# A weight ring of two 1 MB slots cut into four slots of 512 KB, in an RWKV stack on eight cores

## Chip, cores and metric

The kernel runs on all 8 cores of one Trainium2 chip, each with its own slice of the sequences; no core talks to another. The metric is the device time of one execution in microseconds (us), taken on the slowest core.

## What is computed

Two sequences of 8192 positions with 1024 channels go through a pre-norm RWKV stack of four layers (attention by recurrence, then channel mixing) and a last RWKV feed-forward block. Cut to what matters:

```python
for l in range(4):
    h = layernorm(x, ln1_w[l], ln1_b[l]); hh = time_shift(h)
    k  = (h*tmk + hh*(1-tmk)) @ Wk[l].T            # 1024 x 1024
    v  = (h*tmv + hh*(1-tmv)) @ Wv[l].T            # 1024 x 1024
    sr = sigmoid((h*tmr + hh*(1-tmr)) @ Wr[l].T)   # 1024 x 1024
    x = x + (sr * wkv(time_decay[l], time_first[l], k, v)) @ Wo[l].T
    h = layernorm(x, ln2_w[l], ln2_b[l]); hh = time_shift(h)
    kf = square(relu((h*cmk + hh*(1-cmk)) @ Wck[l].T))          # 4096 x 1024
    x = x + sigmoid((h*cmr + hh*(1-cmr)) @ Wcr[l].T) * (kf @ Wcv[l].T)   # Wcv 1024 x 4096
...
x = x + sigmoid(xr @ W_r.T) * (square(relu(xk @ W_k.T)) @ W_v.T)   # last block
```

wkv is a linear recurrence over positions (numerator and denominator, both decayed).

## The kernel before

Each core holds 2240 positions of one sequence in SBUF (`xres`, 128 partitions x 8 channel blocks x 2240) and works on them in five tiles of 448 positions ("tau"). For every layer and every tile it runs through all weights of the layer, so the weights of a layer are read five times. Activations are bf16 with channels on the partitions; a product of one output block of 128 channels adds up 8 (for Wcv 32) matmuls of 128x128 weights by 448 positions in one PSUM bank (`proj_group`, the matmuls are line 385).

Weights come as f32. POOL converts them once, in the order of use, 440 blocks of 8 weight tiles each (`pump`): it loads a block of 512 KB (`wstage`, line 322), casts it to bf16 (`wconv`, line 326) and stores it to a cache in HBM (`wcache`, line 330). This goes on beside the layers until about 3330 us.

From the cache the weights go through a ring in SBUF, `wring`, 2 MB, filled by DMAs of SP's queue (line 348). A layer has 832 weight tiles, in the order Wk, Wv, Wr, Wo (64 each), Wck (256), Wcr (64), Wcv (256); the last block has 192. The ring has two slots of 32 tiles ("quad"). `ws_start` issues the first two quads of a pass; `ws_tile` hands out tiles one by one and notes the product that reads them as the slot's consumer; at the last tile of a quad it issues the quad two places ahead. That transfer waits for the consumers of its slot, for the previous transfer of the slot's queue name, and for the conversion of its four blocks.

All of this is planned in Python: `Builder` appends instructions to one list for each engine, with semaphore waits worked out from the dependencies. An engine runs its own list in order and nothing else paces it; SP's list holds one small load and then the ring transfers.

The order of work of a tile on TensorE: Wk and Wv products; Wr products, while DVE runs the recurrence (the wait for it is entered at DVE line 706); Wo; a layernorm; Wck (its first products wait for DVE's mix, line 573; after the fourth product comes the layernorm of the next tile); Wcr; Wcv. In all stages but Wcv a product reads 8 tiles, so that a quad feeds four products; in Wcv a product reads 32 tiles, a whole quad.

Of the kernel before, what the change touches and what calls it, by code (L numbers as in the profile page):

```python
# [50 lines left out]
def _merge(dst, ev):  # L51
    if ev is None:
        return
    kind, src, val = ev
    key = (kind, src)
    if val > dst.get(key, -1):
        dst[key] = val
# [128 lines left out]
def build_program(n_layers=NLAYERS, with_prep=True, with_ffn=True,  # L186
# [13 lines left out]
    wc_h = nc.dram_tensor("wcache", [NBLK, 128, 1024], BF16,  # L200
                          kind="Internal").ap()

    es = ExitStack()
    with es:
        def sb(name, shape, dt):
            return es.enter_context(nc.sbuf_tensor(name, shape, dt))
# [13 lines left out]
        wring = sb("wring", [128, 8, 1024], BF16)  # L220
# [12 lines left out]
        bld = Builder(nc, es)  # L233
# [55 lines left out]
        for l in range(n_layers):  # L289
            e1 = bld.op("act", lambda q, l=l: q.activation(  # L290
                lam[:, l, :], cvec[:, cv_idx(l, "td"), :], AF.Exp),
                deps=[ev_cv])
# [4 lines left out]
                deps=[ev_cv])  # L297
# [13 lines left out]
        conv = {"g": 0, "conv_ev": [None, None], "wb_ev": [None] * NBLK}  # L311

        def pump(n):
            for _ in range(n):
                g = conv["g"]
                if g >= NGRP:
                    return
                conv["g"] += 1
                s = g % 2
                deps = [conv["conv_ev"][s]] if conv["conv_ev"][s] else []  # L320
                ev_ld = bld.dma("wst%d" % s, "gps", lambda q, g=g, s=s:
                                q.dma_start(wstage[:, s, :], w_h[g]),  # L322
                                deps=deps)
                wb_prev = conv["wb_ev"][g - 2] if g >= 2 else None
                cdeps = [ev_ld] + ([wb_prev] if wb_prev else [])
                ev_cvt = bld.op("gps", lambda q, s=s: q.tensor_copy(  # L326
                    wconv[:, s, :], wstage[:, s, :]), deps=cdeps)
                conv["conv_ev"][s] = ev_cvt
                ev_wb = bld.dma("wcv%d" % s, "gps", lambda q, g=g, s=s:
                                q.dma_start(wc_h[g], wconv[:, s, :]),  # L330
                                deps=[ev_cvt])
                conv["wb_ev"][g] = ev_wb

        wst = {"pos": 0, "end": 0, "issued": 0,
               "slot_consumers": [{} for _ in range(2)], "dma_ev": {}}

        def ws_issue_pair(qd):
            while any(conv["wb_ev"][4 * qd + j] is None for j in range(4)):
                pump(6)
            slot = wst["issued"] % 2  # L340
            wst["issued"] += 1
            deps = [(k[0], k[1], v)
                    for k, v in wst["slot_consumers"][slot].items()]
            wst["slot_consumers"][slot] = {}
            for j in range(4):
                deps.append(conv["wb_ev"][4 * qd + j])
            ev = bld.dma("wr%d" % slot, "sp", lambda q, qd=qd, slot=slot:
                         q.dma_start(
                             wring[:, 4 * slot:4 * slot + 4, :],
                             wc_h[4 * qd:4 * qd + 4].transpose([1, 0, 2])),  # L350
                         deps=deps)
            wst["dma_ev"][qd] = (ev, slot)

        def ws_start(tile_base, ntiles):
            wst["pos"] = tile_base
            wst["end"] = tile_base + ntiles
            p0 = tile_base // 32
            for k in range(2):
                if (p0 + k) * 32 < wst["end"]:
                    ws_issue_pair(p0 + k)  # L360

        def ws_tile(consumer_ev):
            t = wst["pos"]
            wst["pos"] += 1
            qd, ti = t // 32, t % 32
            ev, slot = wst["dma_ev"][qd]
            _merge(wst["slot_consumers"][slot], consumer_ev)
            if ti == 31:
                nb = qd + 2
                if nb * 32 < wst["end"]:  # L370
                    ws_issue_pair(nb)
            ap = wring[:, 4 * slot + ti // 8, (ti % 8) * 128:
                       (ti % 8) * 128 + 128]
            return ap, ev

        def proj_group(moving_fn, nacc, bank, bank_deps, extra_deps=()):
            ev_future = ("e", "pe", bld.cnt["pe"] + 1)
            tiles = [ws_tile(ev_future) for _ in range(nacc)]
            deps = list(bank_deps) + [d for _, d in tiles] + \
                list(extra_deps)  # L380

            def go(q):
                last = None
                for j, (ap, _) in enumerate(tiles):
                    last = q.matmul(banks.t[bank][:, 0:ts], ap, moving_fn(j),  # L385
                                    start=(j == 0), stop=(j == nacc - 1))
                return last
            ev = bld.op("pe", go, deps=deps)
            assert ev == ev_future
            banks.wrote(bank, ev)  # L390
            return ev
# [511 lines left out]
        for l in range(n_layers):  # L903
            e0 = bld.op("dve", lambda q: q.memset(snst[:], 0.0),
                        deps=R_state.wr_deps())
# [3 lines left out]
                        deps=R_bcol.wr_deps() + R_bcol.rd_deps())  # L909
            R_bcol.did_write(e2)  # L910
            for tau in range(ntau):
                ws_start(l * TILES_PER_LAYER, TILES_PER_LAYER)
                if not interleave:
                    if "attn" in dbg_parts:
                        ln_site(tau, 0, "h", cv_idx(l, "ln1_w"),
                                cv_idx(l, "ln1_b"))
                        mixes([(XK0, cv_idx(l, "tmk")),
                               (XV0, cv_idx(l, "tmv")),
                               (XR0, cv_idx(l, "tmr"))])
                        attn_tau(l, tau)  # L920
                    if "cm" in dbg_parts:
                        if "attn" not in dbg_parts:
                            ws_start(l * TILES_PER_LAYER + 256,
                                     TILES_PER_LAYER - 256)
                        ctx2 = ln_front(tau)
                        cm_tau(l, tau, ctx2, None)
                    continue
                ctx2 = attn_tau(l, tau)
                if tau < ntau - 1:
                    nxt = {"l": l, "tau": tau + 1, "newlayer": False}  # L930
                elif l < n_layers - 1:
                    nxt = {"l": l + 1, "tau": 0, "newlayer": True}
                else:
                    nxt = None
                cm_tau(l, tau, ctx2, nxt)

        if with_ffn:
            e2 = bld.op("dve", lambda q: q.memset(bcol2[:, 2:3, :], 0.0),
                        deps=R_bcol.wr_deps() + R_bcol.rd_deps())
            R_bcol.did_write(e2)  # L940
            for tau in range(ntau):
                ws_start(NLAYERS * TILES_PER_LAYER, FFN_TILES)
                ffn_tau(tau)
# [108 lines left out]
```

How the kernel before makes its waits and increments, by code:

```python
            def body(q):  # L142
                for kind, waits, fn, qsem in items:
                    for sem, val in waits:
                        q.wait_ge(sem, val)
                    if kind == "op":
                        fn(q).then_inc(osem, 1)
                    elif kind == "dma":
                        fn(q).then_inc(qsem, 16)
```

## Time and profile before

| | us |
|---|---|
| runs of the kernel before | 6456.35 and 6749.67, median 6603.01 |
| the profiled execution, its own time | 6456.78 |
| its span on the slowest core (core 3) | 6454.6 |
| spans of the eight cores | 6411.8 to 6454.6 |
| TensorE busy in the span | 4028.6 (62 %) |
| VectorE (DVE) busy | 2721.5 (42 %) |
| ScalarE (ACT) busy | 2093.2 (32 %) |
| GpSimd (POOL) busy | 1007.0 (16 %) |

Engine names: PE is TensorE (PEld its weight loads), DVE VectorE, ACT ScalarE, POOL GpSimd, SP the engine that issues the ring's transfers. "A <- B: x, n, m" in a list of waits means that A stood idle for x us in n waits until B was done, the longest of m us. L385 is line 385 of the kernel. The times of the trace are counted from the start of the span. Layer 0 runs from about 362 to 1914 us (its first tile to 769 us), layer 1 to 3347 us, layers 2 and 3 to 6035 us, the last block to the end.

### The profile page before, as it was taken

The page shows a single profiled execution, that of the slowest core. Times are in us where ns is not written, and L with a number is a line of the kernel's source. Part 1 is how long each engine was busy: PE and PEld are TensorE (multiplying, and loading weights), DVE is VectorE, ACT ScalarE, POOL GpSimd, SP SyncE. Part 2 cuts the span into 40 slices and gives each one's busy share as a digit, 9 for nine tenths or more (in the row PEclk, how much of TensorE's full clock was granted, in tenths as well). Part 3 has the DMA queues.
Part 4 walks back from the last instruction along what each step waited for, and adds up shares of the span by engine and source line. Part 5 has one row for each costly group of instructions (what it writes and reads, how often), then busy time and mean ns, then how long its engine had stood idle before and what let it go on. Part 6 is the DMA issues. An engine that isn't in the chain of part 4 may idle for free.

```text
span 6454.6 us, 61242 instructions; the slowest of 8 cores (6411.8 to 6454.6 us)
## 1 busy us (share of the span) xinstructions
PE 4028.6 (62%) x18700; PEld 1907.8 (30%) x18700; DVE 2721.5 (42%) x3884; ACT 2093.2 (32%) x3283; POOL 1007.0 (16%) x1332
## 2 busy tenths in 40 slices
PE   2245447667584856658484775956748668477455
PEld 0022223233242323323242332423324234233222
DVE  3453144343525434343534435434354343542544
ACT  3323032423233242423334333342333424333121
POOL 2332222222323222232221000000000000000000
PEclk6567778788796978878796887978879788788777
DMA  5345546566574756656572432423324233143233
GB/s 172 122 154 179 178 154 222 177 202 196 172 228 161 236 166 204 195 188 209 168 236 90 127 102 78 150 66 118 111 65 150 79 104 127 58 142 120 85 124 100
DMA packets 401659, 954.47 MB, mean 148 GB/s; under 512 B 23136, under 2 KB 33584, under 8 KB 401344
## 3 DMA queue, kind: packets, MB, share of 16 engines
q1 hardware_dynamic: 290544, 576.95, 28.6%
q0 software_dynamic: 100400, 355.26, 16.5%
q10 hardware_dynamic: 10400, 18.35, 0.8%
q8 instruction: 162, 2.65, 0.2%
q14 instruction: 153, 1.25, 0.1%
HBM read 825.95 MB, written 124.52 MB: 147 GB/s over the span
## 4 chain that ended last, share of the span: by engine, by line
PE 34%; DMA 29%; DVE 15%; POOL 7%; ACT 7%; issue 7%; DVEq 0%; ACTq 0%; POOLq 0%; SPq 0%
PE bank L385 30%; DMA wstage<-wsrc 23%; DMA wring<-wcache 6%; POOL wconv L326 5%; PE bank L431 3%; DVE bpool L573 2%; DVE sdf L651 2%; POOL wcache L330 2%; DVE snf L641 2%; DVE snf L501 1%; ACT h L540 1%; DVE snf L496 1%; ACT sdf L682 1%; DVE sdf L676 1%; ACT srf L696 1%
## 5 line engine op out<-in xcount | busy, mean ns | idle before, releaser
L385 PE MATMUL bank<-bpool,wring 128*128 128x448 bf16 x12480 | 2534.0, 364 | 949.9 <-DVE bpool L573 648.7
L385 PEld LDWEIGHTS bank<-bpool,wring 128*128 128x128 bf16 x12480 | 1235.5, 100 | 2271.2 <-issue 1238.0
L326 POOL CAST wconv<-wstage 128x1024 bf16<-128x1024 f32 x440 | 528.8, 1202 | 2171.3 <-DMA wstage<-wsrc 2171.3
L385 PE MATMUL bank<-rwkv,wring 128*128 128x448 bf16 x1280 | 286.8, 392 | 786.1 <-DVE rwkv L706 786.1
L573 DVE SCALAR_TENSOR_TENSOR bpool<-dsq,cvb,h 128x448 bf16<-128x448 bf16 x880 | 629.5, 720 | 90.1 <-DVE bpool L573 4.6
L948 POOL DMA_DIRECT2D out<-xres x5 | 4.3, 853 | 3008.3 <-issue 2649.1
L806 DVE TENSOR_TENSOR sdf<-rwkv,bank 128x448 f32<-128x448 bf16 x160 | 99.3, 621 | 873.8 <-PE bank L385 873.8
L431 PE MATMUL bank<-bpool,ones 128*1 128x448 bf16 x440 | 173.0, 574 | 442.4 <-ACT bpool L415 336.1
L549 DVE COPY bcol<-h 128x8 bf16<-128x8 bf16 x45 | 8.6, 192 | 973.9 <-ACT h L540 973.3
L385 PEld LDWEIGHTS bank<-rwkv,wring 128*128 128x128 bf16 x1280 | 135.2, 107 | 937.7 <-issue 845.2
L595 ACT ACT_TABLE_LOAD x19 | 24.4, 1283 | 1139.6 <-PE bank L385 1139.6
L682 ACT ACTIVATE sdf<-sdf 128x448 f32<-128x448 f32 x160 | 92.3, 577 | 870.3 <-DVE sdf L676 856.3
L501 DVE TENSOR_TENSOR snf<-snf,bank 128x448 f32<-128x448 f32 x440 | 273.4, 621 | 88.4 <-PE bank L478 47.3
L496 DVE TENSOR_TENSOR snf<-xres,bank 128x448 f32<-128x448 f32 x440 | 270.5, 615 | 82.8 <-PE bank L473 82.8
L540 ACT ACTIVATE h<-snf,cvs 128x448 bf16<-128x448 f32 x320 | 212.4, 748 | 282.6 <-DVE h L527 282.6
L330 POOL DMA_DIRECT2D wcache<-wconv x440 | 240.4, 546 | 259.8 <-POOL wconv L326 237.0
L385 PE MATMUL bank<-srf,wring 128*128 128x448 bf16 x1280 | 277.7, 361 | 0.0
L385 PE MATMUL bank<-ekf,wring 128*128 128x448 bf16 x1280 | 268.3, 352 | 0.0
L385 PE MATMUL bank<-ekvf,wring 128*128 128x448 bf16 x1280 | 268.3, 352 | 0.0
L473 PE MATMUL bank<-rows,onesr 1*128 1x448 f32 x110 | 100.3, 1013 | 237.6 <-ACT rows L463 237.6
L322 POOL DMA_DIRECT2D wstage<-wsrc x440 | 237.1, 539 | 0.4 <-issue 0.4
L760 ACT ACTIVATE bpool<-bank 128x448 bf16<-128x448 f32 x160 | 87.1, 544 | 443.6 <-PE bank L385 443.6
(81 smaller groups left out, 4032.8 us busy)
## 6 DMA issues: line engine op xcount, KB each, us to landing
wring<-wcache SPq DMA_DIRECT2D x550, 1024.0 KB, 5.9
wstage<-wsrc POOLq DMA_DIRECT2D x440, 512.0 KB, 5.0
wcache<-wconv POOLq DMA_DIRECT2D x440, 256.0 KB, 2.5
xres<-x ACTq DMA_DIRECT2D x5, 1792.0 KB, 26.5
snf<-x ACTq DMA_DIRECT2D x5, 1792.0 KB, 10.2
out<-xres POOLq DMA_DIRECT2D x5, 1792.0 KB, 7.5
cvs<-cvec SPq DMA_DIRECT2D x1, 192.0 KB, 2.7
```

The lines of the kernel that those rows point to most:

```text
L322: q.dma_start(wstage[:, s, :], w_h[g]),
L326: ev_cvt = bld.op("gps", lambda q, s=s: q.tensor_copy(wconv[:, s, :], wstage[:, s, :]), deps=cdeps)
L330: q.dma_start(wc_h[g], wconv[:, s, :]),
L385: last = q.matmul(banks.t[bank][:, 0:ts], ap, moving_fn(j), start=(j == 0), stop=(j == nacc - 1))
L431: last = q.matmul(banks.t[bank][0:1, 0:ts], ones1[:], mv, start=(c == 0), stop=(c == NCH - 1))
L496: e1 = bld.op("dve", lambda q, c=c, ba=ba: q.tensor_tensor(u[:, c, :], xt[:, c, :], banks.t[ba][:, 0:ts], ALU.mult), deps=udeps + [ctx["e_ ...
L501: e2 = bld.op("dve", lambda q, c=c, bb=bb: q.tensor_tensor(u[:, c, :], u[:, c, :], banks.t[bb][:, 0:ts], ALU.add), deps=[e1, ctx["e_bcb"]])
L540: e3 = bld.op("act", lambda q, c=c: q.activation(h[:, c, 1:ts + 1], u[:, c, :], AF.Identity, bias=cvec[:, bvec, c:c + 1], scale=cvec[:, wv ...
L573: q.scalar_tensor_tensor(bp(base, c), dsq[:, c, :], cvb[:, row, c:c + 1], h[:, c, 0:ts], ALU.mult, ALU.add),
L641: q.tensor_tensor_scan(snf[:, p, 1:ts + 1], lam_b, ekvf[:, p, :], snst[:, p:p + 1], ALU.mult, ALU.add),
L651: q.tensor_tensor_scan(sdf[:, p, 1:ts + 1], lam_b, ekf[:, p, :], sdst[:, p:p + 1], ALU.mult, ALU.add), deps=[e_sn])
L682: e_l1 = bld.op("act", lambda q, p=p: q.activation(sdf[:, p, 0:ts], sdf[:, p, 0:ts], AF.Ln), deps=R_sd.rd_deps() + R_sd.wr_deps())
```

## The change

The ring keeps its 2 MB, and now has four slots of 16 tiles (512 KB, two converted blocks). `ws_start` issues two of these; `ws_tile` issues the one two places ahead at the first tile of each, no longer at the last. There are four queue names (wr0 to wr3) in place of two, and 1100 transfers in place of 550. A line is added above, so that line 385 is 386 after the change and 348 is 349.

```diff
-               "slot_consumers": [{} for _ in range(2)], "dma_ev": {}}
-
-        def ws_issue_pair(qd):
-            while any(conv["wb_ev"][4 * qd + j] is None for j in range(4)):
+               "slot_consumers": [{} for _ in range(4)], "dma_ev": {}}
+
+        def ws_issue_pair(bp_):
+            while conv["wb_ev"][2 * bp_] is None or \
+                    conv["wb_ev"][2 * bp_ + 1] is None:
                 pump(6)
-            slot = wst["issued"] % 2
+            slot = wst["issued"] % 4
...
-            for j in range(4):
-                deps.append(conv["wb_ev"][4 * qd + j])
-            ev = bld.dma("wr%d" % slot, "sp", lambda q, qd=qd, slot=slot:
+            deps.append(conv["wb_ev"][2 * bp_])
+            deps.append(conv["wb_ev"][2 * bp_ + 1])
+            ev = bld.dma("wr%d" % slot, "sp", lambda q, bp_=bp_, slot=slot:
                          q.dma_start(
-                             wring[:, 4 * slot:4 * slot + 4, :],
-                             wc_h[4 * qd:4 * qd + 4].transpose([1, 0, 2])),
+                             wring[:, 2 * slot:2 * slot + 2, :],
+                             wc_h[2 * bp_:2 * bp_ + 2].transpose([1, 0, 2])),
                          deps=deps)
...
-            p0 = tile_base // 32
+            p0 = tile_base // 16
             for k in range(2):
-                if (p0 + k) * 32 < wst["end"]:
+                if (p0 + k) * 16 < wst["end"]:
                     ws_issue_pair(p0 + k)
...
-            qd, ti = t // 32, t % 32
-            ev, slot = wst["dma_ev"][qd]
+            bp_, ti = t // 16, t % 16
+            ev, slot = wst["dma_ev"][bp_]
             _merge(wst["slot_consumers"][slot], consumer_ev)
-            if ti == 31:
-                nb = qd + 2
-                if nb * 32 < wst["end"]:
+            if ti == 0:
+                nb = bp_ + 2
+                if nb * 16 < wst["end"]:
                     ws_issue_pair(nb)
-            ap = wring[:, 4 * slot + ti // 8, (ti % 8) * 128:
+            ap = wring[:, 2 * slot + ti // 8, (ti % 8) * 128:
                        (ti % 8) * 128 + 128]
```

What stands on SP at the end of Wcv of layer 0's first tile and the beginning of the next tile, before (sem_pe is TensorE's count of finished products, q_wcv0 and q_wcv1 the stores of converted blocks, q_wr0 and so on the ring transfers of a slot):

```order
L348 DMA wring<-wcache 128x4x1024 [waits sem_pe,q_wcv0,q_wcv1,q_wr1]
L348 DMA wring<-wcache 128x4x1024 [waits sem_pe,q_wcv0,q_wcv1,q_wr0]
L348 DMA wring<-wcache 128x4x1024 [waits sem_pe,q_wcv0,q_wcv1,q_wr1]
L348 DMA wring<-wcache 128x4x1024 [waits sem_pe,q_wr0]
L348 DMA wring<-wcache 128x4x1024 [waits sem_pe,q_wr1]
```

And after the change, at the same place:

```order
L349 DMA wring<-wcache 128x2x1024 [waits q_wcv0,q_wcv1,q_wr1]
L349 DMA wring<-wcache 128x2x1024 [waits sem_pe,q_wcv0,q_wcv1,q_wr2]
L349 DMA wring<-wcache 128x2x1024 [waits q_wcv0,q_wcv1,q_wr3]
L349 DMA wring<-wcache 128x2x1024 [waits sem_pe,q_wr0]
L349 DMA wring<-wcache 128x2x1024 [waits q_wr1]
L349 DMA wring<-wcache 128x2x1024 [waits sem_pe,q_wr2]
L349 DMA wring<-wcache 128x2x1024 [waits q_wr3]
```

Each row has become two. The second of two rows has no sem_pe here: in Wcv both halves wait for the same product, and the first row has waited for it already. No row waits for anything but its slot and its conversion.

What stands on TensorE at the last two Wcr products and the first two Wcv products of that tile, before:

```order
L385 MATMUL bank5<-bpool,wring 128x448 [waits sem_act,sem_pe]
L385 MATMUL bank5<-bpool,wring 128x448 x7
L385 MATMUL bank4<-bpool,wring 128x448 [waits sem_act,sem_pe]
L385 MATMUL bank4<-bpool,wring 128x448 x7
L385 MATMUL bank1<-bpool,wring 128x448 [waits sem_act,sem_pe,q_wr0]
L385 MATMUL bank1<-bpool,wring 128x448 x7
L385 MATMUL bank1<-srf,wring 128x448 x8
L385 MATMUL bank1<-ekf,wring 128x448 x8
L385 MATMUL bank1<-ekvf,wring 128x448 x8
L385 MATMUL bank0<-bpool,wring 128x448 [waits sem_act,sem_pe,q_wr1]
```

And after the change:

```order
L386 MATMUL bank5<-bpool,wring 128x448 [waits sem_act,sem_pe,q_wr3]
L386 MATMUL bank5<-bpool,wring 128x448 x7
L386 MATMUL bank4<-bpool,wring 128x448 [waits sem_act,sem_pe]
L386 MATMUL bank4<-bpool,wring 128x448 x7
L386 MATMUL bank1<-bpool,wring 128x448 [waits sem_act,sem_pe,q_wr0,q_wr1]
L386 MATMUL bank1<-bpool,wring 128x448 x7
L386 MATMUL bank1<-srf,wring 128x448 x8
L386 MATMUL bank1<-ekf,wring 128x448 x8
L386 MATMUL bank1<-ekvf,wring 128x448 x8
L386 MATMUL bank0<-bpool,wring 128x448 [waits sem_act,sem_pe,q_wr2,q_wr3]
```

The order of the products is the same. In Wcr every second product now waits for a ring transfer, before it was every fourth; in Wcv every product waits for two transfers, before for one.

## Rows read from the trace of the kernel before

**Rows 1.** Waits of TensorE, whole span: us in total, times, longest us.

```profile
PE bank L385 <- DVE rwkv L706: 786.1, 20, 40.8
...
PE bank L385 <- DMA wring<-wcache: 291.4, 167, 20.2
```

**Rows 2.** Same view: 362 to 769, 769 to 3347, 3347 to 6035, 6035 to 6455 us.

```profile
PE bank L385 <- DMA wring<-wcache: 121.6, 15, 20.2
PE bank L385 <- DMA wring<-wcache: 148.6, 123, 3.5
PE bank L385 <- DMA wring<-wcache: 15.3, 24, 1.4
PE bank L385 <- DMA wring<-wcache: 5.9, 5, 1.8
```

**Rows 3.** Ring transfers issued in 769 to 3347 and 3347 to 6035 us: landing times.

```profile
DMA to landing us min/median/max: 5.1/7.1/9.9
DMA to landing us min/median/max: 5.0/5.3/7.5
```

**Rows 4.** Stretches: us, busy of PE, PEld, DVE, ACT, POOL, granted clock, DMA share, GB/s.

```profile
769.00:3347.00 2578.00, 1676.47 (x7850) 793.38 (x7847) 1084.12 (x1499) 852.98 (x1386) 731.87 (x966) 0.82 0.60 194
3347.00:6035.00 2688.00, 1821.70 (x8722) 883.47 (x8720) 1157.58 (x1672) 943.95 (x1533) 31.16 (x35) 0.82 0.34 107
```

**Rows 5.** Timeline of TensorE, 2938 to 3009 us: start, us, what, [idle before].

```profile
2938.19 14.95 PE L385 MATMUL bank<-bpool,wring 128*128 128x448 bf16 x64
2956.57 13.95 PE L385 MATMUL bank<-bpool,wring 128*128 128x448 bf16 x64 [3.43 <-DMA wring<-wcache]
2973.20 13.95 PE L385 MATMUL bank<-bpool,wring 128*128 128x448 bf16 x64 [2.68 <-DMA wring<-wcache]
2988.64 12.27 PE L385 MATMUL bank<-bpool,wring 128*128 128x448 bf16 x64 [1.50 <-DMA wring<-wcache]
3001.94 6.21 PE L385 MATMUL bank<-bpool,wring 128*128 128x448 bf16 x32 [1.03 <-DMA wring<-wcache]
```

**Rows 6.** Waits of TensorE in Wk and Wv: 769.08 to 798.06, 3062.9 to 3090.61 us.

```profile
PE bank L385 <- DMA wring<-wcache: 3.3, 2, 1.7
PE bank L385 <- DMA wring<-wcache: 4.3, 3, 2.1
```

**Rows 7.** Waits of TensorE in Wck and Wcr: 908.92 to 999.14, 3202.58 to 3291.6 us.

```profile
PE bank L385 <- DMA wring<-wcache: 6.2, 4, 2.0
PE bank L385 <- DMA wring<-wcache: 6.1, 4, 2.1
```

**Rows 8.** Waits of TensorE in Wr: 798.47 to 850.52, 3091.02 to 3144.3 us.

```profile
PE bank L385 <- DMA wring<-wcache: 2.3, 2, 1.3
PE bank L385 <- DMA wring<-wcache: 1.4, 1, 1.4
```

**Rows 9.** Waits of TensorE in Wcv: 999.55 to 1056.15, 3292.01 to 3347.1 us.

```profile
PE bank L385 <- DMA wring<-wcache: 7.0, 6, 2.2
PE bank L385 <- DMA wring<-wcache: 5.7, 6, 2.3
```

**Rows 10.** Groups, Wcv of the first tile, 596 to 769 us: busy, mean, idle, releaser.

```profile
L326 POOL CAST wconv<-wstage 128x1024 bf16<-128x1024 f32 x25 | 26.4, 1057 | 106.7 <-DMA wstage<-wsrc 106.7
L385 PE MATMUL bank<-bpool,wring 128*128 128x448 bf16 x67 | 22.6, 507 | 108.9 <-DMA wring<-wcache 108.9
```

**Rows 11.** Ring transfers issued at 2947.2 and at 2953.3 us.

```profile
L348 SPq DMA_DIRECT2D wring<-wcache x1: 359/359/359, 2947.2 to 2947.2; - x1
...
DMA to landing us min/median/max: 9.2/9.2/9.2
L348 SPq DMA_DIRECT2D wring<-wcache x1: 360/360/360, 2953.3 to 2953.3; - x1
...
DMA to landing us min/median/max: 6.9/6.9/6.9
```

**Rows 12.** The page, part 6: DMA issues, KB each, median us to landing.

```profile
wstage<-wsrc POOLq DMA_DIRECT2D x440, 512.0 KB, 5.0
```

More of the change, by code:

```diff
@@ L344, in ws_issue_pair @@
             wst["slot_consumers"][slot] = {}
-            for j in range(4):
-                deps.append(conv["wb_ev"][4 * qd + j])
-            ev = bld.dma("wr%d" % slot, "sp", lambda q, qd=qd, slot=slot:
+            deps.append(conv["wb_ev"][2 * bp_])
+            deps.append(conv["wb_ev"][2 * bp_ + 1])
+            ev = bld.dma("wr%d" % slot, "sp", lambda q, bp_=bp_, slot=slot:
                          q.dma_start(
-                             wring[:, 4 * slot:4 * slot + 4, :],
-                             wc_h[4 * qd:4 * qd + 4].transpose([1, 0, 2])),
+                             wring[:, 2 * slot:2 * slot + 2, :],
+                             wc_h[2 * bp_:2 * bp_ + 2].transpose([1, 0, 2])),
                          deps=deps)
-            wst["dma_ev"][qd] = (ev, slot)
+            wst["dma_ev"][bp_] = (ev, slot)
         def ws_start(tile_base, ntiles):
```

## The prediction

> **What bounds the kernel now.** I read the list of waits of TensorE first, because TensorE has the longest chain of work. Two entries matter here [rows 1]. TensorE idles 786.1 us before the Wo product, where DVE still works on the recurrence; the change does not touch that. And it idles 291.4 us, in 167 waits, for weight tiles that the ring has not got yet. That second entry is what the change is about, so the question is where it lies. The same list cut into four stretches [rows 2] says: 121.6 us in the first sequence tile of layer 0, 148.6 us in the other nine tiles of layers 0 and 1, only 15.3 us in the ten tiles of layers 2 and 3, 5.9 us in the last block.
>
> The reason for that split stands in the landing times [rows 3]: a 1 MB ring transfer lands 7.1 us after its issue (median) up to 3347 us, and 5.3 us after it later. In the first stretch POOL converts weights and the DMA engines move 194 GB/s, later 107 GB/s [rows 4]. TensorE needs 12.27 us for 64 products and 6.21 us for 32 as the rows print them [rows 5], so (12.27 - 6.21) / 32 = 0.189 us per product and 6.05 us per 32 tiles. Before the change, the transfer of a quad (32 tiles) starts when the quad two places ahead of it is consumed, so it has exactly one quad's time, 6.05 us, to land. 5.3 us fits, 7.1 us does not.
>
> **The change part by part.** Ring and bytes stay the same; 550 transfers of 1 MB become 1100 of 512 KB. A half (16 tiles) is issued when the half four places ahead of it is consumed. The new test at the first tile of a half looks like a shorter lookahead (two halves), but it acts only while the program is written out: SP's queue holds nothing but ring transfers after the first one, and its rows wait for slots alone, so on the chip SP always runs four halves ahead.
>
> *Stages of 8-tile products (Wk, Wv, Wr, Wo, Wck, Wcr and the last block).* A half now has three halves' time, 3 x 3.03 = 9.1 us, for 512 KB, where a quad had 6.05 us for 1 MB. Even a half that took the whole 7.1 us of a quad would be in time. These waits should go. I sum them stage by stage over the nine tiles of 769 to 3347 us: Wk and Wv 26.9 us in 24 waits (first and last of the nine: 3.3 and 4.3 [rows 6]); Wck and Wcr 54.6 us in 38 (6.2 and 6.1 [rows 7]). After 3347 us it is 7.2 us in 12 waits of the 15.3 [rows 2], and 5.9 us in 5 in the last block. Together 94.6 us in 79 waits. The waits in Wr (10.8 us over the nine tiles, 2.3 and 1.4 in the first and last [rows 8]) give nothing, because Wr is followed by the long wait for DVE, 786.1 / 20 = 39 us a tile, which starts at Wv and not at Wr [rows 1]. Wo has no ring wait: the ring fills in that pause.
>
> The profile counts a gap from the modelled end of the last product, 6.21 - 32 x 0.189 = 0.15 us after the next one could have started. So each removed wait is worth 0.15 us more: 79 x 0.15 = 12 us. And after waits of 3.43 and 2.68 us the next 64 products took 13.95 us instead of 12.27, while after 1.50 us they did not [rows 5]; I count five such places in these stages, 5 x 1.7 = 8 us. Sum of the gain: 94.6 + 12 + 8 = 115 us.
>
> *Wcv (32-tile products).* Here one product reads two halves. Both slots come free at the same moment, when the product two places ahead ends, and the next product waits for both transfers. That is the old rule: 1 MB in one product's time. The nine tiles' 56.2 us in 50 waits (7.0 and 5.7 in first and last [rows 9]) stay. Bounds: the second issue costs SP 0.36 us [rows 11]; if the pair landed later by that, and as landing minus product time is shared between two products, 0.18 us x 72 products = 13 us is lost. If the early first half helped, all 56.2 could go. The nearest row is that transfers of one queue overlap in flight: one issued at 2947.2 landed at 2956.4, the next, issued at 2953.3, at 2960.2 [rows 11], 3.8 us later for 1 MB, though each took 6.9 us or more. Then the packets set the time, not the count of transfers. I take 0.
>
> *First tile of layer 0.* Its 108.9 us of waits in Wcv are for conversion: POOL's casts idled 106.7 us in that window for their own loads [rows 10]. Halves need two converted blocks rather than four, but a Wcv product needs both halves. At the end one half instead of a quad has still to land, 0 to 3 us. I take 0, and nothing for the earlier stages of this tile, which conversion overtakes.
>
> *What is given back.* TensorE in the first ten tiles finishes some 100 us sooner, conversion does not, so about 100 / 269 = 0.4 tile of layer 2 (2688 / 10 = 269 us a tile [rows 4]) now runs beside conversion. A contended tile takes 2578 / 9 = 286 us, 17 us more than a free one, of which about 6 to 7 us remain in Wcv and some on DVE: 0.4 x 10 = 4 us. The tighter ring traffic will leave a few waits: I put 5 % of the gain, 5 us.
>
> Sum: 115 - 9 = 106 us off the span of 6454.6 us, 6348.6 us; the execution's own time is 2.2 us longer than its span, so 6351 us against 6456.8 us, 1.6 % less. The median shown for before, 6603 us, is the mean of 6456 and 6750; my number belongs beside the 6456 us.
>
> **The rivals.**
> 1. *Wcv gains too.* Each tile would enter Wcv with four landed halves, and the first half of each pair would land while the second is in flight. Price: 56.2 us, 5.3 us after 3347 us, and 60 x 0.15 = 9 us for the pitch: 70 us more, 6281 us. For it: a contended tile is 17 us longer than a free one, so there is up to 9 x 17 = 158 us to get. Against it: the wait needs both halves, and their bytes are the same.
> 2. *The waits move.* Ring at full pace is 1.048 MB / 6.05 us = 173 GB/s; conversion's load and store bring the stretch to 194 GB/s with the ring at its present mean pace of 26 x 1.048 MB / 286 us = 95 GB/s, so about 99 GB/s are conversion's. Together 272 GB/s in the dense stages, and the best seen is 1.048 MB in 3.8 us, 276 GB/s [rows 11]. If this ceiling bites, transfers lengthen as they queue, and half the gain returns in Wck and Wv: 6351 + 53 = 6404 us.
> 3. *Slower: halves pay the fixed part of a transfer twice.* The place is Wcv. The nearest row for 512 KB, on POOL's queue, lands in 5.0 us, hardly less than 1 MB on SP's [rows 12, 3]. If two halves landed one after the other in 10.0 us, each Wcv product would be 10.0 - 6.05 = 3.95 us late: 160 products x 3.95 = 632 us, less the 61 us already there, 6351 + 571 = 6920 us. It decides from the point where two halves together need more than 6.05 us in the free tiles, 0.75 us over the 5.3 us now. Against it are the overlapping transfers [rows 11]. The Trainium skill's page "DMA: Bandwidth & Descriptors" (Rules for kernel authors) speaks for it: it wants at least 1 MiB per transfer, and its fit (Anatomy of one DMA) of 2.0 us plus bytes over 436 GB/s gives, as an estimate, 3.2 us for a half and 6.4 us for two in a row, by which Wcv would be 160 x (6.4 - 6.05) = 56 us late, about as much as now. The trace's overlap row speaks against adding them.
> That the change does nothing (SP paced by the new two-half test) I give no chance, for the reason in SP's rows.
>
> **How the numbers follow.** Forecast as worked out: 0.60. Rival 1: 0.16. Rival 2: 0.18. Rival 3: 0.06. Two per cent is about what a measurement of this kernel can tell from no change: 129 us, below 6328 us. Faster by over 2 %: most of rival 1 (0.15) and a sixth of the forecast's own spread (0.10), 0.25. Slower by over 2 %: rival 3, 0.06. Within: 0.69. The range reaches to rival 1's price at the low end, 6280, and past rival 2's 6404, with Wcv's 13 us and a gain that shrinks by 30 us more, to 6450 at the high end.
>
> **What would show it.** Right: the ring entry of TensorE's waits falls from 291 to about 190 us, of which 109 in the first tile; almost none in Wk, Wv, Wck, Wcr; about 6 us a tile in Wcv up to 3300 us. Rival 1 would leave Wcv empty; rival 2 would leave waits in Wck and Wv; rival 3 would show in waits after 3347 us, where there are hardly any now. The forecast is wrong if 512 KB transfers in the free stretch land no sooner than 5 us, or if DVE's wait before Wo grows by what TensorE saves.

## The result, and the profile after

The changed kernel takes 0.9786 of the time before, 95 % interval 0.9718 to 0.9855: 2.1 % less, between 1.5 and 2.8 %. The medians over all runs are 6646.5 us before (10 runs, 6456.4 to 6867.7) and 6394.7 us after (11 runs, 6325.5 to 6834.3). Some executions of either kernel are up to 8 % longer, with a lower granted clock on the cores of one die or of both; the ratio leaves these out, and the one profile that fell into such an execution (late release, below) is read on cores of the other die.

The profiled execution took 6350.1 us (span 6348.2 us), 1 us from the forecast of 6351. That agreement is partly luck. The forecast said 1.6 % less and put 0.69 on a change within 2 %; the chip says 2.1 %, with an interval that still holds the 1.6. This one profiled execution lost some 30 us in its last block; the lowest runs of the two kernels, 6325.5 and 6456.4 us, are 2.0 % apart. The stretch view of that block, on core 0 and then on core 3 (columns as in [rows 4]), shows it:

```profile
5930.00:6348.00 418.00, 198.30 (x887) 91.78 (x885) 191.84 (x276) 75.06 (x88) 4.26 (x5) 0.77 0.28 97
5930.00:6348.00 418.00, 236.61 (x935) 104.11 (x933) 196.96 (x284) 77.09 (x92) 4.26 (x5) 0.69 0.31 104
```

Core 3, the slowest, had a granted clock of 0.69 where core 0 had 0.77, and its TensorE was busy 236.6 us for 935 instructions, 0.253 us each, instead of 198.3 us for 887, 0.224 us each. The second profile of the same kernel (below) has no such loss and a span of 6325.4 us.

TensorE's waits in the whole span, as in [rows 1], are now:

```profile
PE bank L386 <- DVE rwkv L707: 804.6, 20, 41.4
...
PE bank L386 <- DMA wring<-wcache: 173.2, 65, 19.2
```

and in the four stretches of [rows 2], by the same times although the tiles now begin sooner (in the last one there is no such row any more):

```profile
PE bank L386 <- DMA wring<-wcache: 110.2, 8, 19.2
PE bank L386 <- DMA wring<-wcache: 56.1, 44, 2.6
PE bank L386 <- DMA wring<-wcache: 6.9, 13, 1.3
```

The entry for the ring fell from 291.4 to 173.2 us, and 110.2 of that lie in the first stretch, that of the first tile. The wait for DVE before Wo grew from 786.1 to 804.6 us: what Wr saved (its ring waits were 16.4 us over all tiles) came back there, as it had to. Ring transfers issued in the contended tiles (752 to 3226 us) and later (3226 to 5907 us), against [rows 3]:

```profile
DMA to landing us min/median/max: 3.4/5.5/9.7
DMA to landing us min/median/max: 3.3/4.0/7.8
```

A half lands 5.5 us after its issue beside conversion, with 9.7 us at worst, and 4.0 us later on. In the timeline of a contended tile, against [rows 5], 288 matmuls of Wck and Wcr run through without a gap, where there were four waits before; all that is left stands in Wcv:

```profile
2841.42 57.51 PE L386 MATMUL bank<-bpool,wring 128*128 128x448 bf16 x288
2899.16 1.67 PE L386 MATMUL bank<-bpool,wring 128*128 128x448 bf16 x8 [0.23 <-DMA wring<-wcache]
...
2905.65 1.67 PE L386 MATMUL bank<-bpool,wring 128*128 128x448 bf16 x8 [0.28 <-DMA wring<-wcache]
...
2912.28 1.68 PE L386 MATMUL bank<-bpool,wring 128*128 128x448 bf16 x8 [0.41 <-DMA wring<-wcache]
...
2920.52 1.67 PE L386 MATMUL bank<-bpool,wring 128*128 128x448 bf16 x8 [2.02 <-DMA wring<-wcache]
...
2933.99 1.67 PE L386 MATMUL bank<-bpool,wring 128*128 128x448 bf16 x8 [1.21 <-DMA wring<-wcache]
```

The time of each stretch, from the first Wk product of a tile to that of the next, in two profiles of either kernel and in two of the experiments (us, slowest core of each):

| stretch | before | before again | after | after again | halves, quads' rule | Wcv split |
|---|---|---|---|---|---|---|
| first tile of layer 0 | 407.1 | 411.9 | 391.4 | 394.4 | 397.6 | 395.2 |
| nine contended tiles | 2578.4 | 2573.7 | 2474.6 | 2473.9 | 2582.7 | 2399.4 |
| ten free tiles | 2687.8 | 2698.3 | 2681.0 | 2684.8 | 2701.9 | 2671.6 |
| last block | 419.3 | 412.4 | 440.8 | 409.8 | 413.8 | 410.9 |
| span | 6454.6 | 6459.9 | 6348.2 | 6325.4 | 6456.4 | 6240.5 |

### The profile page after: what moved, and what is told of

The parts are those of the page before. It is cut to its first block, busy times and chain, and to the rows that moved or that the text cites. A ratio compares the mean times of both kernels' runs of the same rounds, so it can differ in the third digit from the quotient of the medians.

```text
span 6348.2 us, 63498 instructions; the slowest of 8 cores (6308.5 to 6348.2 us)
## 1 busy us (share of the span) xinstructions
PE 4019.2 (63%) x18700; PEld 1918.4 (30%) x18700; DVE 2722.4 (43%) x3884; ACT 2092.9 (33%) x3283; POOL 1010.9 (16%) x1332
## 4 chain that ended last, share of the span: by engine, by line
PE 49%; DVE 19%; DMA 13%; ACT 10%; issue 6%; POOL 3%; DVEq 0%; SPq 0%; ACTq 0%; POOLq 0%
PE bank L386 43%; DMA wstage<-wsrc 8%; DMA wring<-wcache 5%; PE bank L432 4%; DVE sdf L652 3%; DVE snf L642 3%; DVE bpool L574 3%; DVE snf L502 2%; POOL wconv L326 2%; ACT h L541 2%; DVE snf L497 1%; ACT sdf L683 1%; ACT srf L697 1%; DVE sdf L677 1%; ACT sdf L688 1%
## 5 line engine op out<-in xcount | busy, mean ns | idle before, releaser
L386 PEld LDWEIGHTS bank<-bpool,wring 128*128 128x128 bf16 x12480 | 1249.4, 101 | 2139.1 <-issue 1056.6
L386 PE MATMUL bank<-rwkv,wring 128*128 128x448 bf16 x1280 | 287.4, 393 | 804.6 <-DVE rwkv L707 804.6
L497 DVE TENSOR_TENSOR snf<-xres,bank 128x448 f32<-128x448 f32 x440 | 270.5, 615 | 79.7 <-PE bank L474 79.7
```

The lines of the kernel that those rows point to most:

```text
L386: last = q.matmul(banks.t[bank][:, 0:ts], ap, moving_fn(j), start=(j == 0), stop=(j == nacc - 1))
L497: e1 = bld.op("dve", lambda q, c=c, ba=ba: q.tensor_tensor(u[:, c, :], xt[:, c, :], banks.t[ba][:, 0:ts], ALU.mult), deps=udeps + [ctx["e_ ...
```

## The experiments

Two questions were open. Is it the time that a transfer has to land (when its slot is released and when its product needs it) that makes the gain, or the smaller size of the transfers? And what is the remaining 173 us? All ratios are to the kernel before on the same chip.

**The changed kernel again.** No edit.

> The changed kernel once more, as the measure for the other three on this chip. In its first profile the slowest core ran the last block (5930 us to the end) at a granted clock of 0.68 where core 0 had 0.77. Theory: that is a disturbance of that one execution, so here the last block is at 0.75 to 0.79 on every core again, the span falls to about 6325 to 6335 us, and the gain over the kernel before is about 125 us (1.9 to 2.0 %), of which some 104 us lie in the nine contended tiles and 8 to 16 us in the first tile of layer 0. Rival: the last block is slower because of the change (its transfers or its denser products); then it shows 0.68 again and the gain stays at 106 us (1.6 %).

Measured: the profiled execution took 6327.3 us. The last block on the slowest core:

```profile
5930.00:6325.00 395.00, 213.30 (x979) 99.84 (x976) 199.53 (x288) 80.02 (x97) 4.27 (x5) 0.78 0.34 113
```

A granted clock of 0.78 again, 409.8 us against 440.8. So the loss in the first profile (0.69 on its slowest core; the expectation's 0.68 was core 2's) was that execution's own. Against the mean of the two profiles of before the gain is 6457.3 - 6325.4 = 132 us of span: 15 in the first tile, 102 in the nine contended ones, 8 in the ten free ones, 6 in the last block. The slowest core is another one in each profile; medians over all eight cores of the two profiles of either kernel give 12, 100 and 10 us for the first three.

**Halves under the rule of quads.** Every product that reads a half counts as reader of both halves of its quad, and waits for both:

```diff
             _merge(wst["slot_consumers"][slot], consumer_ev)
+            _merge(wst["slot_consumers"][slot ^ 1], consumer_ev)
...
+            quad = (wst["pos"] - 1) // 32
             deps = list(bank_deps) + [d for _, d in tiles] + \
-                list(extra_deps)
+                list(extra_deps) + \
+                [wst["dma_ev"][2 * quad + i][0] for i in range(2)]
```

> Transfers of 512 KB as after the change, but a half is released only when both halves of its quad are consumed, and a product waits for both halves of its quad: the rule of the kernel before with twice as many transfers. Theory (the time that a transfer has to land decides, not its size): the waits come back in Wk, Wv, Wck and Wcr, TensorE's ring entry is again 270 to 310 us, and the time is that of the kernel before, ratio 0.995 to 1.005. Rival (smaller transfers, more of them in flight, land sooner): the ring entry stays near 175 us and the ratio near 0.98.

Measured: 6458.3 us, without an interval; the eight cores took 6401.9 to 6456.4 us, against 6411.8 to 6454.6 in the kernel before. The waits in the four stretches:

```profile
PE bank L389 <- DMA wring<-wcache: 117.8, 16, 19.1
PE bank L389 <- DMA wring<-wcache: 143.1, 115, 3.2
PE bank L389 <- DMA wring<-wcache: 19.0, 27, 2.3
PE bank L389 <- DMA wring<-wcache: 2.7, 2, 2.2
```

They are those of [rows 2] again, 282.7 us in all, with 1100 transfers of 512 KB. By stage, over the nine contended tiles, 27.8 us lie in Wk and Wv and 46.1 us in Wck and Wcr (26.9 and 54.6 in the kernel before). In these stages the smaller size alone is worth some 8 us of waits at most; the release and the need by halves are worth the rest.

**Late release, early need.** The first of these two lines alone.

> As after the change, but a half is released only when both halves of its quad are consumed; a product still waits for its own half alone. The first half then has one quad's time (6.05 us) for 512 KB, the second 9.1 us. Theory: the first half lands in about 5 us while POOL converts, so most of the gain stays, with a few waits back in Wk, Wv, Wck, Wcr (15 to 40 us), ratio 0.982 to 0.990. Rival (the gain needs the early release): waits of 80 us and more come back in these stages, ratio 0.993 to 1.0.

Measured: ratio 0.988, interval 0.982 to 0.994. Waits on core 0, 769 to 3347 us:

```profile
PE bank L387 <- DMA wring<-wcache: 62.8, 61, 2.3
```

47 us of them are Wcv's, as after the change; 14 us are back in Wk, Wv, Wck and Wcr. Core 0 is the best of the four; cores 1 to 3 have 81.0, 73.1 and 69.6 us there, and the cores of the changed kernel's second profile 48.3 to 55.3 over the nine tiles. So a half that has one quad's time to land is mostly in time, and most of the gain stays, as expected. The ratio is 0.9 points above that of the change, with intervals that overlap; cores 0 to 3 took 6331.9 to 6355.4 us, against 6303.2 to 6323.0 in that second profile, by which the early release is worth some 30 us, 0.5 %.

**Wcv in two runs.** The 32 matmuls of a Wcv product are planned as two operations of 16 into the same bank, so each waits for its own half and releases it:

```diff
-            ev_future = ("e", "pe", bld.cnt["pe"] + 1)
-            tiles = [ws_tile(ev_future) for _ in range(nacc)]
+            for j0 in range(0, nacc, 16):
+                n = min(16, nacc - j0)
+                ev_future = ("e", "pe", bld.cnt["pe"] + 1)
+                tiles = [ws_tile(ev_future) for _ in range(n)]
```

> As after the change, and each Wcv product of 32 tiles is issued as two runs of 16 into the same bank, each waiting for its own half and releasing it. Theory: the 56 us of waits that are left in Wcv of the nine contended tiles, and the 7 us later, come from the rule that one product needs and frees two halves at once; they go, the ring entry falls to about 110 us (the first tile alone), and the time falls by another 60 to 75 us, ratio to the kernel before 0.967 to 0.973. Rival (ring and conversion together are at the ceiling of what the DMA engines deliver): the waits stay or move into other stages, ratio 0.976 to 0.983.

Measured: ratio 0.966, interval 0.962 to 0.970. The waits (first tile, then 3347 to 6035 us; in the contended tiles there is no row):

```profile
PE bank L390 <- DMA wring<-wcache: 100.3, 12, 10.8
PE bank L390 <- DMA wring<-wcache: 0.9, 1, 0.9
```

and the beginnings of three Wcv products of a contended tile:

```profile
2314.79 1.68 PE L390 MATMUL bank<-bpool,wring 128*128 128x448 bf16 x8
...
2320.84 1.68 PE L390 MATMUL bank<-bpool,wring 128*128 128x448 bf16 x8
...
2326.90 1.68 PE L390 MATMUL bank<-bpool,wring 128*128 128x448 bf16 x8
```

They stand 6.05 us apart, TensorE's own pace. The nine contended Wcv stages take 435.8 us where they took 490.2 and 497.6 us. So the waits that were left came from one rule in the code, that a product needs and frees both halves at once, and not from a limit of the DMA engines.

**The kernel before again.** No edit.

> The kernel before once more, for a second profile of it: how far the first tile of layer 0 and the nine contended tiles differ from one execution to the next. Theory: POOL's 104th block of layer 0 is stored some 745 us after the start, as in the four profiles after the change (738.6 to 747.3 us), and not at 752.6 us as in the one profile of before; 6 to 10 us of the first tile's gain are then not the change's. The rest repeats: ring entry 280 to 300 us, nine contended tiles 2570 to 2590 us. Rival (halves speed the conversion up): the 104th block is stored at 750 us or later again.

Measured: 6461.8 us, ring waits in the four stretches

```profile
PE bank L385 <- DMA wring<-wcache: 126.9, 17, 21.9
PE bank L385 <- DMA wring<-wcache: 144.8, 112, 4.3
PE bank L385 <- DMA wring<-wcache: 20.4, 25, 2.4
PE bank L385 <- DMA wring<-wcache: 1.5, 3, 0.7
```

The second half of the theory held (293.6 us in all, nine tiles in 2573.7 us), the first fell: the 104th block is stored at 759.7 us, later still than 752.6. With halves it is stored at 738.6, 743.0, 744.6, 746.5 and 747.3 us. Medians over the eight cores say the same: 746.5 to 750.4 us in the three profiles with quads (the third is the next experiment's), 739.3 to 741.0 in the five with halves. So the first tile's gain is mostly not chance.

**Quads without conversion beside them.** The kernel before, but POOL converts layer 0's blocks alone and all layers read these:

```diff
-                if g >= NGRP:
+                if g >= TILES_PER_LAYER // 8:
...
-                             wc_h[4 * qd:4 * qd + 4].transpose([1, 0, 2])),
+                             wc_h[4 * qm:4 * qm + 4].transpose([1, 0, 2])),
```

with `qm = qd % 26`, and the waits for converted blocks taken from the same blocks.

> The kernel before with its 1 MB quads, but POOL converts the 104 blocks of layer 0 alone, and every later layer and the last block read these (the later layers' own weights are left out of the computation, the bytes through the ring are the same). Theory (a quad is late because conversion shares the DMA engines): ring transfers issued after 800 us land in about 5.3 us, the nine tiles of 769 to 3347 us are as long as the free ones, 264 to 268 us each, their ring waits fall from 149 us to below 15 us, and the time falls by 9 x 20 = 180 us to about 6275 us, ratio 0.970 to 0.975. Rival (quads are late by themselves, the contention is only a part): waits of more than 50 us stay in these tiles and the ratio is above 0.98.

Measured: 6263.0 us against 6464.7 us, the lowest of the kernel before beside it: 0.969, without an interval. Waits (362 to 769, 769 to 3347, 3347 to 6035 us) and the landing of transfers issued from 800 to 3250 us:

```profile
PE bank L387 <- DMA wring<-wcache: 132.6, 16, 21.1
PE bank L387 <- DMA wring<-wcache: 5.6, 11, 1.4
PE bank L387 <- DMA wring<-wcache: 11.6, 14, 1.8
```

```profile
DMA to landing us min/median/max: 5.2/5.5/7.2
```

1 MB lands in 5.5 us, the nine tiles take 2386.8 us or 265 each, and their waits are 5.6 us. Quads are late because conversion's transfers run at the same time; without them even a quad's time is enough. Not all of the gain is the ring's: Wr and Wo with the pauses behind them, in which TensorE waits for DVE, took 983 us over the nine tiles in place of 1002 (medians over the eight cores).

**Loads ahead of casts.** On top of the split Wcv, POOL issues the load of block g + 1 before it casts block g:

```diff
+                if g + 1 < NGRP:
+                    load(g + 1)
+                ev_ld = conv["ld"][g]
```

> The kernel with Wcv in two runs of 16, and POOL issues the load of block g+1 before the cast of block g, so that a load runs beside cast and store. Theory: what is left of the ring entry (about 100 us, all in Wcv of the first tile) is POOL's serial chain of load, cast and store; a block then takes 5 to 6 us instead of 7 to 8, the waits of the first tile fall to 0 to 30 us, conversion ends at 2400 to 2700 us instead of 3400, and the time falls by another 70 to 100 us, ratio 0.950 to 0.957. Rival (the DMA engines are full while ring and conversion run): a block takes 7 us and more, or ring waits come back in the later tiles, ratio 0.96 or more.

> Halves, Wcv in two runs of 16 and loads ahead of the casts once more, for an interval: its first run took 6171.5 us against 6461.8 to 6464.7 us of the kernel before beside it. Theory: ratio 0.952 to 0.958. Rival (that run was a lucky one): above 0.96.

Measured: 6171.5 us in the first run; in the second, with more executions, ratio 0.9554, interval 0.9531 to 0.9577. This is the best version of the study. The waits of the second run (362 to 769 and 769 to 3347 us), and its stretch 1000 to 1800 us, beside conversion, in the columns of [rows 4]:

```profile
PE bank L400 <- DMA wring<-wcache: 3.2, 7, 0.8
PE bank L400 <- DMA wring<-wcache: 5.2, 15, 0.7
```

```profile
1000.00:1800.00 800.00, 548.97 (x2616) 264.96 (x2616) 375.06 (x488) 273.70 (x446) 403.90 (x537) 0.82 0.87 278
```

The first tile fell from 395 to 282 and 280.5 us. Conversion went faster than expected: between the 32nd and the 104th block one is stored every 3.7 and 3.6 us, and 440 blocks are converted by 1922.8 and 1887.7 us. The nine tiles take 2434 and 2423 us, 24 to 34 us more than with the split alone, and in the second run the ring's waits are only 5.2 us of that. In the first of the two runs Wr and Wo with the pauses behind them are 489 and 534 us long, against 479 and 524. DVE's rows show at least one cause. One instruction of its recurrence, a scan, over three tiles each without conversion beside them (quads, 1040 to 1835 us), beside conversion (split Wcv, 1025 to 1823 us) and beside the faster conversion (first run, 928 to 1758 us):

```profile
L653 DVE TENSOR_TENSOR_SCAN sdf<-lam,sdst,ekf 128x448 f32<-128x448 f32 x24 | 27.6, 1151 | 2.5
L658 DVE TENSOR_TENSOR_SCAN sdf<-lam,sdst,ekf 128x448 f32<-128x448 f32 x24 | 30.2, 1259 | 2.5
L668 DVE TENSOR_TENSOR_SCAN sdf<-lam,sdst,ekf 128x448 f32<-128x448 f32 x24 | 34.7, 1446 | 2.5
```

The same scan takes 1151, 1259 and 1446 ns as a mean (on the eight cores 1151 to 1152, 1195 to 1302 and 1324 to 1448): the denser the conversion, the slower DVE works beside it, and the later TensorE goes on to Wo. Over the nine tiles Wr and Wo with their pauses take 983, 1004 and 1022 us in these three runs (medians over the eight cores). Where the two get in each other's way, no run here shows.

**Loads ahead, with quads.** The same edit on the kernel before.

> The kernel before with its 1 MB quads, and only POOL's loads issued ahead of the casts. Theory: the first tile of layer 0 gets about 110 us shorter as with halves; conversion ends near 1900 us instead of 3440, moves the same bytes in half the time and so crowds the ring more while it lasts, so quads wait more for each contended tile (25 to 40 us instead of 16) but in some five tiles instead of nine; the time is 6290 to 6360 us, ratio 0.975 to 0.985, so that halves and the split are worth another 2 to 3 % on top. Rival (the ring's share falls so far that the gain in the first tile is lost again): ratio 0.99 or more.

Measured: ratio 0.9888, interval 0.9855 to 0.9921, a smaller gain than expected. Waits in the stretches 362 to 769, 769 to 3347 and 3347 to 6035 us, and the landing of ring transfers issued from 700 to 1880 us:

```profile
PE bank L395 <- DMA wring<-wcache: 49.9, 13, 6.5
PE bank L395 <- DMA wring<-wcache: 118.2, 48, 7.0
PE bank L395 <- DMA wring<-wcache: 17.4, 25, 1.9
```

```profile
DMA to landing us min/median/max: 6.1/8.8/12.8
```

The first tile gains 78 us, not 110, and the nine tiles gain nothing: fewer of them are contended, but a quad now lands 8.8 us after its issue, against 6.05 us that it has, and the first three of them take 318 to 325 us each, where the kernel before has 283 to 288 and the split halves with the same loads 273 to 277. All in all the same faster conversion is worth about 1.1 % with quads and, from 0.966 to 0.955, about as much on top of the split: there the first tile gains more and the contended tiles lose a little, mostly to DVE.

**Eight slots of 256 KB.** Slots of one block, Wcv in four runs of 8.

> Eight slots of 256 KB (8 tiles, one converted block), each issued when the one eight places ahead is consumed, and Wcv in four runs of 8. Theory: no ring wait was left outside the first tile, so nothing is gained there; the first tile ends 1 to 3 us earlier, ratio as with Wcv in two runs, 0.962 to 0.970. Rival (the fixed part of a transfer costs, as the halves under the quads' rule hint, whose free tiles took 14 us more): waits come back, 20 us and more in the ten free tiles, ratio 0.970 or more.

Measured: ratio 0.9669, interval 0.9633 to 0.9706, as with two runs. No ring wait is left in the contended tiles. The first tile did not get shorter but takes 409.2 us, since the 104th block is stored at 764.8 us; its end follows that block by 7.6 us, against 11.3 with the split halves. The medians over the eight cores are 403.8 us for this tile, against 389.5 with the split halves.

## Why the prediction was right, and where it was wrong

*The stages of 8-tile products: right.* Their waits are gone, but for 6.8 us in the first and 2.7 us in the second profile at Wk, which follows Wcv. Against the mean of the two profiles of before, Wk and Wv became 30 us shorter over the nine tiles and Wck and Wcr 76 us, Wr and Wo with their pauses 6 us longer: 100 us, where the sum had 99 (81.5 us of waits, 62 times 0.15 us, 8 us of longer matmuls after waits). Medians over the eight cores give 27, 66 and 6, so 88. The halves under the quads' rule show that it is for the reason given, and the quads without conversion show that contention is what made them late.

*Wcv: nearly right.* It was taken at 0, and the two profiles after have 490.2 and 497.6 us against 506.5 and 493.8 before, 6 us less; medians over the eight cores give 11 less. The bound below it, that all 56 us could go, was reached by changing the product, not by the halves.

*What failed first: "I take 0, and nothing for the earlier stages of this tile, which conversion overtakes".* The first tile is 15 us shorter (409.5 as the mean of two, 394.4; 12 us by the medians over the cores). The last transfer's part was within its 0 to 3 us: the tile ends 16.5 and 15.8 us after the 104th block's store with quads, 13.2 and 14.0 us with halves. The other 12 us are conversion itself, 7 to 9 of them between the 32nd and the 104th block: that stretch takes 515.8, 516.5 and 521.6 us in three profiles with quads and 507.7 to 510.6 us in five with halves. Medians over the eight cores give 510 to 516 us with quads and 505 to 507 with halves, though single cores of one profile differ by up to 19 us. I held conversion for POOL's own chain, which the change leaves alone. A chain it is, but its loads run beside the ring's transfers: in these 72 blocks a load lands on average 4.72 to 4.77 us after its issue with quads and 4.62 to 4.65 us with halves (medians over the eight cores), and 72 times the difference of about 0.12 us is 9 us. The halves under the quads' rule have this gain too (508.2 us), so it comes with the size of the transfers and not with the release; with 256 KB it was lost (523 us, loads of 4.84 us). Why 512 KB is kinder to the loads than the other two sizes was not settled.

*What failed second: "What is given back", 9 us.* Its 5 us of new waits came (the 6.8 and 2.7 us at Wk), but the nine tiles became 102 us shorter all the same; its 4 us in layer 2 did not show. I had conversion end with the ninth tile, at about 3330 us, but in the kernel before its last block is stored at 3436.8 us, so the first free tile already ran beside it for some 90 us. That tile took 271.1 and 272.9 us before and 267.0 and 270.5 after, when conversion ran beside it for some 180 and 150 us. The ten free tiles together became 8 us shorter, where the sum had 9 before the loss.

By stretches, the sum had nothing for the first tile, 99 - 5 us for the nine contended tiles, 9 - 4 for the ten free ones and 7 for the last block; measured are 15, 102, 8 and 6. So 15 of the 26 us between 106 and 132 are the first tile's, which I had taken at 0, and most of the others are the loss that I had put against the gain. They moved the result from just within to about 2 %. The chances were drawn too tight around a sum that I had cut on one side only: every term that no row settled had been set to zero or to a loss.

*The rivals.* Rival 1 (Wcv gains too) did not happen, rival 2 (the waits move) neither, with at most 6.8 us of waits in Wk, Wv, Wck and Wcr; and the best version moves 278 GB/s for 800 us at a DMA share of 0.87, more than the 272 GB/s that I took for nearly the ceiling. Rival 3 (halves pay twice) is refuted by the halves under the quads' rule: the same time as quads, 6456.4 against 6454.6 and 6459.9 us of span. A half without conversion beside it lands in

```profile
DMA to landing us min/median/max: 3.3/3.5/9.7
```

3.5 us after its issue (split Wcv, 3500 to 5900 us), so two in a row would be 7 us; they overlap. The Trainium skill's page "DMA: Bandwidth & Descriptors" (Anatomy of one DMA) has a fit, made for transfers that GpSimd issues, that gives 3.2 us as an estimate for 512 KB and 4.4 us for 1 MB. On SP's queue the trace shows 3.5 us, near it, and 5.3 us [rows 3], above it. The Trainium skill's rule of at least 1 MiB per transfer (same page, Rules for kernel authors), kept in this ring of 2 MB, would have cost 3.4 %, the distance from 1 to the 0.966 of halves with Wcv split.

## What to carry to other kernels

In a ring of fixed size, ask how long a transfer has between the release of its slot and the first use of its data, and compare that with its landing time in the same stretch, contention included; cutting slots finer lengthens that time only if the consumers release and need the pieces one by one. A product that reads two slots at once keeps the old rule, so split the consumer along with the ring. And read where the waits are by stretch before summing: a background load that ends half way moves all of them into one half.

## What the runs showed of the hardware that was not expected

In the last block of one execution (5930 us on) the granted clock was 0.68 and 0.69 on cores 2 and 3 and 0.77 on core 0. Cores 2 to 5, of both dies, had a granted clock of 0.81 for 168 to 201 us of it, which the other four did not have there; they took 434 to 441 us for the block, against 409 to 412, and the other stretches of the slowest core were as long as in the second profile, within 4 us. Conversion's pace went with the size of the ring's transfers though their bytes are the same: on the slowest cores 72 blocks took 509 us beside 512 KB, 518 us beside 1 MB and 523 us beside 256 KB. And DVE's instructions take longer while POOL converts, the scan above 1151 ns without conversion, 1259 beside it and 1446 beside the faster one on the cores read, and the pauses in which TensorE waits for DVE grow with it.
